# Reordered work in the first head pair and at the end of the routing, with unread products on TensorE

### Which function is being tuned?

```
x = x + xattn(layernorm(x), ctx, ctx, length)
    q, k, v = layer_norm(..) @ Wq + bq, layer_norm(ctx) @ Wk + bk, ... @ Wv + bv
    q, k = rope(q), rope(k)
    attn = softmax(where(valid, q @ k.T / 8, -inf))
    return (attn @ v) @ Wo + bo
x = x + ffn(layernorm(x))
    weights, idx = top_k(softmax(xf @ gate_w.T), 2);  weights /= sum(weights)
    out_e = (silu(xf @ w1[e].T) * (xf @ w3[e].T)) @ w2[e].T
    return sum over the 2 chosen e of weight * out_e
```

### What does the change do?

In the first pair, the rows of ones of `K2` are set at the start instead of ahead of the first parts, the halves and swaps of the last query units are made earlier and shared otherwise among the engines, and ScalarE calls the exponential once ahead of its first use. Between the first pair's projections and its second slot, TensorE multiplies 8, 12 times 1, 3, 4, 5 times 1 and 2 times 4 products whose result is never read. At the end of the routing, VectorE's chain has fewer instructions and fewer waits and another order, TensorE counts earlier batches ahead of the last one, GpSimd moves two scatters behind the low ones, SyncE reads registers for one tile instead of six ahead of the first load, and 24 unread products stand in place of 9 with one wait less in front. In the setup two low halves move past the bias. The diff, cut to its core:

```diff
                         first_project(n)
                     pe.wait_ge(ones_made, 2)
+
+                    def warm_up(n):
+                        for _ in range(n):
+                            pe.matmul(pv[:, 1, :], ident_b[:], XH[:, 0, 0:QC], start=True, stop=True)
+
+                    warm_up(8)
                     for n in range(pl.block_parts):
                         part(0, 0, n // len(pl.parts), n % len(pl.parts))
+                        warm_up(1)
+                    warm_up(3)
                     max_row(0, 0)
+                    warm_up(4)
                     for b_, qt, h in pl.parts_of(-2) + pl.parts_of(-1):
                         part(0, b_, qt, h)
+                        warm_up(1)
                     pe.wait_ge(cos_done, QK_UNITS)
                     pe.wait_ge(v_lo_made, pl.v_units)
                     for s in range(LAG):
                         slot(0, s, False)
+                        warm_up(4)
                     body(pair, pe)
...
-                    for m in range(4):
+                    for m in range(3):
                         first_evacuate(m)
                         first_swap(m)
                     first_high(0)
+                    first_evacuate(3)
+                    first_swap(3)
+                    first_high(1)
                     first_evacuate(4)
                     first_swap(4)
-                    first_high(1)
                     first_evacuate(5)
                     first_high(2)
                     first_high(3)
@@ -905,14 +921,15 @@
                             first_high(highs[v])
                     for m in range(4 + min(2, pl.v_units), 6):
                         first_high(m)
-                    first_evacuate(6)
-                    first_evacuate(7)
+                    for m in range(6, 8):
+                        first_evacuate(m)
+                        first_swap(m)
+                    act.activation(exp_ready[:], key_bias[:, 0:1], ACT.Exp)
                     max_row(0, 0)
+                    first_high(6)
+                    first_high(7)
                     for s in range(LAG):
                         slot(0, s, False)
-                        if s == 0:
-                            first_high(6)
-                            first_high(7)
                     body(pair, act)
...
+                    for a in range(2):
+                        dve.memset(K2[a][HD:HD + 1, :], 1.0).then_inc(ones_made, 1)
                     for m in range(6):
                         first_cosines(m)
-                        if m >= 2:
-                            first_low_k(m - 2)
+                        if m == 1:
+                            for a in range(2):
+                                dve.tensor_copy(next_v[:, a, :, 2 * HD], validc[:])
                         if 1 <= m < 5:
                             first_turn(m - 1)
-                    for a in range(2):
-                        dve.tensor_copy(next_v[:, a, :, 2 * HD], validc[:])
-                    turns = {0: 4, 1: 5}
-                    for v in range(pl.v_units):
-                        if v in turns:
-                            first_turn(turns[v])
+                        if m >= 2:
+                            first_low(m - 2)
+                    first_turn(4)
+                    first_v_low(0)
+                    first_low(4)
+                    first_turn(5)
+                    for v in range(1, pl.v_units):
                         first_v_low(v)
-                    for m in range(4 + min(2, pl.v_units), 6):
-                        first_turn(m)
                     first_cosines(6)
                     first_cosines(7)
-                    for a in range(2):
-                        dve.memset(K2[a][HD:HD + 1, :], 1.0).then_inc(ones_made, 1)
                     for n in range(pl.block_parts):
                         part(0, 0, n // len(pl.parts), n % len(pl.parts))
                     max_column(0, 0)
                     first_turn(6)
+                    for b_, qt, h in pl.parts_of(-2):
+                        part(0, b_, qt, h)
                     first_turn(7)
-                    for b_, qt, h in pl.parts_of(-2) + pl.parts_of(-1):
+                    for b_, qt, h in pl.parts_of(-1):
                         part(0, b_, qt, h)
                     for s in range(LAG):
                         slot(0, s, False)
...
-                    first_low_q(4)
...
-                    for c in range(2):
-                        first_load_q((c,), first_q_loaded[c])
+                    first_load_q((0,), first_q_loaded[0])
+                    first_swap(6, (0,))
+                    first_swap(7, (0,))
+                    first_load_q((1,), first_q_loaded[1])
                     load_v(0, 0)
-                    first_swap(6, (0, 1))
-                    first_swap(7, (0, 1))
                     first_load_q((2, 3), q_loaded[0])
...
-                sp.wait_ge(owner_made, 1)
+                sp.wait_ge(tables_made, 2)
                 sp.sem_inc(load_turn, 1)
-                first = [place_of(i) for i in range(TURN)]
+                first = place_of(0)
                 for c in range(CH):
                     sp.wait_ge(scattered_low[c], 16 * QT)
-                for i in range(TURN):
-                    fetch(i, *first[i])
+                fetch(0, *first)
+                for i in range(1, TURN):
+                    fetch(i, *place_of(i))
                 load(TURN)
...
                 pool.wait_ge(ids_made, 1)
+                EARLY = QT + 2
                 for c in range(CH - 2):
                     scatter_low(c)
-                    scatter_high(c)
+                    set_high(c)
+                    scatter_high(range(c * QT, min((c + 1) * QT, EARLY)))
                 for c in range(CH - 2, CH):
                     scatter_low(c)
...
 
+                scatter_high(range(EARLY, 2 * QT), True)
                 for c in range(CH - 2, CH):
-                    scatter_high(c, True)
+                    set_high(c)
+                    scatter_high(range(c * QT, (c + 1) * QT), True)
                 pool.wait_ge(scattered_high, 16 * ST)
...
+                def shares(c):
+
+                    mine = ew[:, c % 2]
+                    dve.wait_ge(exp_made, c + 1)
+                    then(dve.tensor_scalar(mine[:, 1, :], mine[:, 0, :], 1.0, None, ALU.add))
+                    then(dve.reciprocal(mine[:, 2, :], mine[:, 1, :]))
+                    then(dve.tensor_tensor(mine[:, 3, :], mine[:, 0, :], mine[:, 2, :], ALU.mult))
...
-                    for k in range(2):
-                        then(dve.tensor_tensor(g8[k][:], slot_of[:], pick[k][:], ALU.mult))
-                        then(dve.tensor_reduce(slot_f[:, k, :], g8[k][:], AX_X, ALU.add))
-
-                    then(dve.tensor_tensor(slot_f[:, 2, :], slot_f[:, 0, :], slot_f[:, 1, :], ALU.min))
-                    then(dve.tensor_tensor(slot_f[:, 3, :], slot_f[:, 0, :], slot_f[:, 1, :], ALU.max))
-                    dve.tensor_copy(slot[:, :, batch(c)], slot_f[:, 2:4, :]).then_inc(slots_made, 1)
...
+                    then(dve.tensor_tensor(picked_slots[:].rearrange("p k t e -> p k (t e)"),
+                                           slot_of[:].rearrange("p t e -> p (t e)").unsqueeze(1).to_broadcast([P, 2, QT * E]),
+                                           picks[:].rearrange("p k t e -> p k (t e)"), ALU.mult))
+                    then(dve.tensor_reduce(slot_f[:].rearrange("p k t -> p (k t)"),
+                                           picked_slots[:].rearrange("p k t e -> p (k t) e"), AX_X, ALU.add))
+                    dve.tensor_tensor(slot[:, 0, batch(c)], slot_f[:, 0, :], slot_f[:, 1, :], ALU.min).then_inc(slots_made, 1)
+                    dve.tensor_tensor(slot[:, 1, batch(c)], slot_f[:, 0, :], slot_f[:, 1, :], ALU.max).then_inc(slots_made, 1)
+                    note(dve.tensor_tensor(first_low[:, c % 2, 0, :], slot_f[:, 0, :], slot_f[:, 1, :], ALU.is_lt))
+                    then(dve.tensor_tensor(first_low[:, c % 2, 1, :], slot_f[:, 0, :], slot_f[:, 1, :], ALU.is_gt))
+                def weigh_low(c):
+                    then(dve.tensor_tensor(ew_part[:, 0:2, :], ew[:, c % 2, 2:4, :], first_low[:, c % 2, :, :], ALU.mult))
+                    dve.tensor_tensor(row_weights[:, batch(c)], ew_part[:, 0, :], ew_part[:, 1, :], ALU.add).then_inc(low_weighted, 1)
+                def weigh_high(c):
+                    note(dve.tensor_tensor(ew_part[:, 2, :], ew[:, c % 2, 2, :], first_low[:, c % 2, 1, :], ALU.mult))
+                    then(dve.tensor_tensor(ew_part[:, 3, :], ew[:, c % 2, 3, :], first_low[:, c % 2, 0, :], ALU.mult))
+                    dve.tensor_tensor(high_weight[:, batch(c)], ew_part[:, 2, :], ew_part[:, 3, :], ALU.add).then_inc(high_weighted, 1)
...
-                        weights((step - 3) // QT - 2)
+                        shares((step - 3) // QT - 2)
+                        weigh_low((step - 3) // QT - 2)
```

(100 more changed lines are left out.)

37 lines of the change are left out of this document (18 added, 19 removed).

### What did one profiled run look like?

One profiled execution on the slowest core, in us unless ns is written; L12 is line 12 of the kernel. 1 busy time (PEld: TensorE's weight loads), 2 busy tenths in 40 slices (PEclk: granted clock), 3 DMA queues, 4 the chain that ended last, 5 costly groups with the idle time before them and its releaser, 6 DMA issues. The chain is left out here.

```text
span 1237.4 us, 33107 instructions
## 1 busy us (share of the span) xinstructions
PE 1088.0 (88%) x13015; PEld 711.1 (57%) x13015; DVE 982.7 (79%) x1789; ACT 729.3 (59%) x1297; POOL 648.3 (52%) x458
## 2 busy tenths in 40 slices
PE   1457999999999999999999999999969946999996
PEld 1323566566556656656665665666648932666663
DVE  5866999899899999989989999999945763555553
ACT  2524666666666666666666666666645632555553
POOL 1043783685477478368547646834449553333332
PEclk9686999999999999999999999999988976999999
DMA  8033331532423333252242333317536422332330
GB/s 274 1 95 79 83 92 49 132 82 64 124 72 92 87 86 88 54 130 80 68 119 78 93 80 91 84 41 219 195 115 225 166 86 76 55 56 50 59 53 10
DMA packets 104446, 117.02 MB, mean 95 GB/s; under 512 B 47389, under 2 KB 86494, under 8 KB 103006
## 3 DMA queue, kind: packets, MB, share of 16 engines
q1 hardware_dynamic: 91406, 100.01, 29.0%
q0 software_dynamic: 7152, 8.43, 3.8%
q10 hardware_dynamic: 5728, 6.38, 1.7%
HBM read 39.46 MB, written 36.87 MB: 62 GB/s over the span
## 5 line engine op out<-in xcount | busy, mean ns | idle before, releaser
L822 ACT ACTIVATE prob<-sc,key_bias 128x512 f32<-128x512 f32 x640 | 404.9, 683 | 154.9 <-PE sc L676 150.5
L950 DVE TENSOR_REDUCE part_max<-mx 128x1 f32<-128x427 f32 x768 | 418.4, 591 | 49.0 <-PE mx L693 49.0
L1092 POOL TENSOR_TENSOR prob_lo<-prob 128x1024 bf16<-128x1024 f32 x128 | 242.2, 1892 | 225.1 <-ACT prob L822 225.1
L962 DVE TENSOR_TENSOR prob_lo<-prob 128x1024 bf16<-128x1024 f32 x192 | 273.8, 1426 | 10.3 <-ACT prob L822 6.6
L720 PE MATMUL pv<-VV,prob 128*128 128x65 bf16 x2560 | 269.4, 193 | 3.7 <-POOL prob_lo L1092 3.5
L722 PE MATMUL pv<-VV,prob_lo 128*128 128x65 bf16 x2560 | 270.5, 196 | 0.0
L721 PE MATMUL pv<-VV,prob 128*128 128x64 bf16 x2560 | 269.3, 193 | 0.0
L720 PEld LDWEIGHTS pv<-VV,prob 128*128 128x128 bf16 x2560 | 240.6, 99 | 39.2 <-POOL prob_lo L1092 7.3
L721 PEld LDWEIGHTS pv<-VV,prob 128*128 128x128 bf16 x2560 | 238.1, 98 | 26.8 <-issue 0.6
L693 PE MATMUL mx<-K,Q 128*128 128x427 bf16 x768 | 238.4, 352 | 15.7 <-DVE K L1048 7.6
L675 PE MATMUL sc<-Q,K 128*128 128x512 bf16 x640 | 245.3, 383 | 0.6 <-ACT prob L822 0.6
(11 more groups left out here) (211 smaller groups left out, 1470.1 us busy)
## 6 DMA issues: line engine op xcount, KB each, us to landing
expert_inputs<-zeros SPq DMA_DIRECT2D x129, 129.0 KB, 2.7
we<-in_w_exp SPq DMA_DIRECT2D x8, 1536.0 KB, 7.8
Q<-we SPq DMA_DIRECT2D x45, 256.0 KB, 3.8
attention_out<-o_out SPq DMA_DIRECT2D x64, 128.0 KB, 1.9
o_in<-attention_out SPq DMA_DIRECT2D x16, 512.0 KB, 4.0
q32s<-q SPq DMA_DIRECT2D x126, 64.0 KB, 2.0
K<-we SPq DMA_DIRECT2D x48, 160.0 KB, 4.0
VV<-next_v SPq DMA_DIRECT2D x16, 322.5 KB, 3.8
```

The source lines that it names most:

```text
L822: act.activation(prob[:, s % PRING, j, :], sc[n % 2][:], ACT.Exp, bias=key_bias[:, t:t + 1], scale=HD ** -0.5).then_inc(exp_done, 1)
L950: dve.tensor_reduce(part_max[:, b_ % 2, qt, h:h + 1], mx[:, pl.part_banks(qt, h)[0]:pl.part_banks(qt, h)[-1] + 1, 0:pl.width], mybir.AxisL ...
L962: dve.tensor_tensor(prob_lo[:, s % PRING, 0:g, :], prob[:, s % PRING, 0:g, :], hi_half(prob[:, s % PRING, 0:g, :])[:, :, 1::2], ALU.subtra ...
L1092: pool.tensor_tensor(prob_lo[:, s % PRING, 0:g, :], prob[:, s % PRING, 0:g, :], hi_half(prob[:, s % PRING, 0:g, :])[:, :, 1::2], ALU.subtr ...
```

### How fast was the old version?

| | |
|---|---|
| Time, median of 3 runs | 1241.28 us (1240.6 to 1242.82) |
| The profiled execution | 1239.33 us, span 1237.4 us |
| Busy share of TensorE matmul, VectorE, ScalarE, GpSimd | 88%, 79%, 59%, 52% |
| Mean granted TensorE clock | 0.956 |
| TensorE busy, 80 to 100 us | 8.87 us of 20, clock 0.70 |
| TensorE busy, 130 to 140 us | 10.00 us of 10, clock 1.00 |
| TensorE busy, 1010 to 1040 us | 8.88 us of 30, clock 0.50 |

### What was expected?

TensorE was taken to bound the kernel, starved in two places by short chains on other engines and then at 1.2 GHz. 1241.3 - 10 - 12 = 1219 us, 8 times in 10 between 1211 and 1229.

### Did it help?

New time over old: 0.9846, so faster.

The changed kernel takes 1221.61 us (median of four, 1218.57 to 1226.99), beside 1240.99 for the kernel before (1240.6 to 1242.82): a ratio of 0.9846, 95% interval 0.981 to 0.9882, or 19.4 us less. The profiled execution has a span of 1220.1 us, 17.3 less than before.

A forecast was written before the change was run, and what follows sets the result against it.

The forecast's parts named there:

- 10 and 12: The gains taken off 1241.3 us: 10 us from the first pair, 12 us from the routing's end and first expert tile.
- The first maxima wait for ones that need nothing; 3.5 us go, and 2 more by earlier halves.: First pair: two settings of ones, 1.45 us each, move to idle VectorE, about 3.5 us; earlier high halves, about 2.
- The unread products of the first pair hold the clock and give 3 us.: First pair's scores, at clock 0.50: unread products hold the clock through the waits and give back about 3 us.
- 10 us from the first pair.: First pair in all: earlier ones and halves, held clock, earlier exponential table and last queries' load save 10 us.
- 13 us up to the first expert tile, by a shorter VectorE chain, one tile's registers instead of six and a warm start.: Routing's end: tables from 1023.8 to about 1017, first load near 1020, first tile 2 us shorter; 13 us.
- Less 1 or 2 us because the high scatters hold up the first stores.: After routing: high scatters now hold up GpSimd's first result stores, costing 1 or 2 of the 13 us.
- 24 warm products bring 2 us.: First expert tile: its 12 products take 4.65 us at half clock; 24 warm products in front should bring 2 us.

### Why the time came inside the range, and which steps missed

The main cause of the gain of 19.4 us is two chains of other engines, ahead of TensorE, that were made shorter: with the first pair and the setup changed alone the kernel took 1228.44 us instead of 1240.66, 12.2 less (9.9 to 14.9 by the 95% interval), and with the routing's end alone 1232.69, 8.0 less (5.1 to 11.7). The forecast of 1219 us was made of 10 and 12. The routing gave less than forecast and the first pair, by its median, more; that the sum held is in part luck.

- *The first maxima wait for ones that need nothing; 3.5 us go, and 2 more by earlier halves.* Right in the sum, not in its parts: the first row maximum starts 5.1 us earlier. VectorE ends its last cosine product only 0.8 us earlier (83.73 instead of 84.49 us), and 0.7 of that is there already at the first projection; the other 4.3 us are the two settings of ones and the product that had to follow them.
- *The unread products of the first pair hold the clock and give 3 us.* Wrong. Without the 40 products the time was 1222.0 us, beside 1221.6 with them, and attention ended at 905.68 us, among the five traces with them (904.71 to 908.07). They did hold the clock at 1.00 between 90 and 100 us, where it was 0.72 without them, but scores that come half a microsecond earlier only wait longer for the next pair's weights, and after the products end TensorE stands idle there either way (2.25 us with them, 1.21 without).
- *10 us from the first pair.* Near, though the products gave nothing: 12.2 by the time of the part alone, 9.8 in the changed kernel's trace. What fills the gap is probably the chain behind the maxima: the last queries' halves are made ahead of the first scores, their load is issued 10.4 us earlier, and TensorE's wait of 2.57 us for it, which ended at 113.0 us, is gone. No run changed this chain by itself.
- *13 us up to the first expert tile, by a shorter VectorE chain, one tile's registers instead of six and a warm start.* Near: 14.4 in the changed kernel's trace, 11.5 in the trace without the first pair's products and 10.2 with the routing alone, all with the same code there. In the changed kernel's trace the tables are ready 8.6 us earlier beyond the first pair's shift (7 forecast), the first load 11.7 earlier (11.6 forecast), and the first 12 products take 2.87 us instead of 4.65. One reading behind it was wrong: the 3.08 us that VectorE stood were put down to TensorE's counts, but the products that it needed had ended 2.5 us before it went on.
- *Less 1 or 2 us because the high scatters hold up the first stores.* This is the step that failed in size: 6.9 us in the changed kernel's trace, 6.5, 3.5 and 1.6 in the other three traces with the new routing and paced scatters. The mechanism was named and its end was not followed. A store mostly takes 4.6 to 4.7 us from issue to issue, since each waits for the landing of the one before, and a tile takes 4.74. A store chain that starts 6.3 to 10.3 us behind its first result is therefore still 2.9 to 5.8 us behind at the last of 39 tiles, where it is 1.3 us in the kernel before. The scatters are spaced by waits on their own landings and ended only 11.5 us earlier than before, while the first result came 24.2 earlier. With the pacing of the scatters taken away the stretch from the first tile to the end went back from 201.5 to 195.1 us, though that kernel lost more ahead of the first tile (1226.6 us in all).
- *24 warm products bring 2 us.* Right where they stand, 1.8 to 2.0 us in the first tile. At the end nothing of it was seen: with 9 instead of 24 the kernel took 1220.9 us, and in its trace the stores stayed 2.9 us and more behind their results. The times scatter by more than 2 us, so they alone would not settle it.

The Trainium skill says in "DMA: Bandwidth & Descriptors", section "Anatomy of one DMA", that the fixed cost of a DMA is mostly completion, the receipt of the write, and not set-up. The trace agrees in that the landing is the larger part: between two stores GpSimd issues for 1.56 us and waits 3.07 for the landing (1.99 ahead of the last store). The same page of the Trainium skill states under "Rules for kernel authors" that an accumulating DMA must wait for an earlier one that touches the same bytes; the stores here all add into `out`, and each waits so. No run here tried them without that wait.

### What carries over to other kernels?

Before counting what a shorter chain wins, ask of each engine behind it when it is free, and compare the pace of the work that it must then catch up with: here 4.6 to 4.7 us a store against 4.74 us a tile meant that a store chain 6.3 to 10.3 us late was still 2.9 to 5.8 late after 39 tiles. Unread products that raise the clock are worth something only if the work they make faster ends a wait; find the wait that comes next first. And when two parts of a change act far apart, time each alone: here the two parts added up to within 1 us of the whole, while the forecast's two terms were off by 2 and 4, the first of them within the noise.

### What did the runs show of the hardware that was not expected?

VectorE several times went on well after the products that it waited for had ended, with no releaser that the profile names, while GpSimd issued indirect scatters one behind the other or just after. In the kernel before it was 2.5 us (products ended at 1012.08, VectorE at 1014.59). In the two runs whose last ten scatters did not wait for landings it came in the first expert tile: 5.5 us (1016.76 to 1022.28), and 2.9 us (1019.88 to 1022.75) with 9 products as well; none of the traces with pacing has such a pause in the expert tiles. What held it was not shown. The profile's two instruction queues moved no packet between 1000 and 1024 us in either of these two runs, so nothing there points to a fetch of instructions.

The granted clock of one and the same stretch differed between executions: 0.83 in one trace and 1.00 in another at 80 to 90 us, 0.68 and 1.00 at 110 to 115 us, with the same instructions of the first pair and a difference of 2.8 us at the first copied output (115.25 and 112.45 us). The Trainium skill says in "TensorE: Matmul & The Clock Gate", Part 1, that the number of products at the lower clock varies from run to run of one kernel; these traces agree. The changed kernel's four times lie 8.4 us apart, those of the kernel before 2.2; how much of that is the clock was not shown.
